# Fetch of expert outputs as steps of an attention pipeline, and context groups ahead of x groups

## The chip, the cores and the metric

The kernel runs on one core of a Trainium2 chip. The metric is the device time of one execution in microseconds, the median of the runs.

## The reference, cut to what matters

Tokens are 64 sequences x 64 positions x 128 features (4096 rows, 32 tiles of 128 rows). All is float32.

```python
x = x + tanh(g_xattn[0]) * cross_attention(_layernorm(x), ctx)      # 16 heads of 8, blocks of 64
h = _layernorm(x)
# _L0_ffn_ref, two layers:
h = h + _attn(_ln(h, ...)) ; h = h + _token_moe(_ln(h, ...))        # layer 0: the 2 best of 8 experts of each token
h = h + _attn(_ln(h, ...)) ; h = h + _seq_moe(_ln(h, ...))          # layer 1: the 2 best of 8 experts of each sequence
x = x + tanh(g_ffn[0]) * h
# _L1_xattn_ref, the recurrence: gates of [q, k, v] = [x, ctx, ctx], decay matrix, heads, group norm
x = x + tanh(g_xattn[1]) * recurrence(_layernorm(x), ctx)
x = x + tanh(g_ffn[1]) * int8_linear(_layernorm(x))
```

## The kernel before

All activations of the 4096 rows stay in SBUF, and the stages run one behind the other, each over 32 tiles. An attention stage is a software pipeline: each engine runs a list of (lag, step), and in iteration i the step with lag k works on tile i - k; semaphores order the engines. The token experts of layer 0 run in 71 turns of 128 rows; their outputs go to a DRAM tensor (`y_rows`), and each token's two rows are gathered from there by GpSimd with indirect DMAs (`fetch`), two for each tile, into two SBUF regions. VectorE adds them with their weights into `inner` (`combine`, `combine_second`) and takes the row statistics of all 32 tiles (`row_stats`); then the second self-attention begins, whose first step on VectorE is the normalisation (`norm_step`). Later, before the recurrence, TensorE transposes groups of four tiles of the context and of normalised x, ScalarE evacuates them, and TensorE multiplies both with the gates' weights (`gates_group`); the context groups are loaded into two buffers, each when the transposes of the group two before it are done.

Of the kernel before, what the change touches and what calls it, by code (L numbers as in the profile page):

```python
# [14 lines left out]
NT = TOK // P  # L15
# [33 lines left out]
NEG = -1e30  # L49
MAGIC = 12582912.0  # L50

ROW0_PAIRS = 3.0
# [53 lines left out]

SEAM = 4


# [44 lines left out]
def build(nc, A, out):  # L154
    with ExitStack() as ctx:
# [195 lines left out]
        pt_ready pts_ready yt_ready yts_ready o_ready recip_ready y_ready outp_ready x_updated bias_added  # L351
        pre_tr pre_sb logits_ps logits_sb route_link route_exp mask_ready rank_ps slot_link onehots_ready inv_used rows_known xa_stored turn_tr turn_x turn_w1 turn_w2 turn_hid turn_gelu turn_out turn_y first_added xg0_loaded xg1_loaded xg2_loaded xg3_loaded y0_stored y1_stored y2_stored y3_stored in0_loaded in1_loaded in2_loaded in3_loaded hmean_ready seqlog_ready
        place_ps place_link tables_ready w1s_ready w2s_ready hs_ready quad_hid quad_gelu quad_out quad_added
        rows_ps rows_added
        xg_tr cg_tr xg_sb cg_sb gates_ps gates_sb gate_link gexp_ready gln_ready
        csum_ps avec_ready adiag_ready a_ready d_ready ctil_ready qcopy_ready col_ready sum_ready cent_ready sqsum_ready gained negmd_ready emd_ready
        vb16_ready gn_link square_ready gve_ready gstd_ready nbias_ready late_loaded x0_loaded x1_loaded x2_loaded x3_loaded inner_ready biased fin_link qb_ready amax_ready amrow_ps
        amrow_done scale_ps scale_ready q8_ready q8t_ps q8t_ready acc8_ready o1_ready o3_ready xb_ready
# [7 lines left out]
        y_stored = [S["y0_stored"], S["y1_stored"], S["y2_stored"], S["y3_stored"]]  # L366
        in_loaded = [S["in0_loaded"], S["in1_loaded"], S["in2_loaded"], S["in3_loaded"]]

# [3 lines left out]
        EARLY = 20  # L372
        CH_CROSS, CH_EARLY, CH_LATE, CH_PRE0, CH_SELF1, CH_PRE1, CH_MLSTM, CH_NORM1 = range(8)

# [6 lines left out]

        UPD = {"x": 0, 0: NT, 1: 4 * NT, "m": 5 * NT}
        NCHUNK = 4
# [71 lines left out]
        def _(sp):  # L455
# [47 lines left out]

            sp.wait_ge(S["x_updated"], UPD[0] + NT + 2 * NT)
            expert_load(1)
# [23 lines left out]
        def _(pool):  # L529
# [97 lines left out]
            def kbd_step(base):  # L627
                def fn(t, par):

                    pool.wait_ge(S["qk_ready"], base + t + 1)  # L630
                    for g in range(SPT):
                        i = pool.tensor_tensor(km[:, par, g, :, :],  # L632
                                               kts[:, par, g:g + 1, :].to_broadcast([P, 8, SEQ]),
                                               kmask[:, :, :], ALU.mult)
                    i.then_inc(S["kbd_ready"], 1)
                return fn
# [18 lines left out]

            def fetch(t):

                for c, dst in enumerate((y_first, y_second)):
                    pool.indirect_dma_start(tile(dst, t), None, y_d, bass.IndirectOffsetOnAxis(slot_of[:, c, t:t + 1], 0)  # L659
                                            ).then_inc(in_loaded[t // (NT // 4)], 16)  # L660

# [8 lines left out]
            for b in range(XBUFS):  # L670
                pool.wait_ge(y_stored[b], 16 * len(range(b, NTURN, XBUFS)))
            for t in range(NT):
                fetch(t)
            pipeline(pool, [(2, kbd_step(ATT[1])), (3, bias_step(1))])
            def second_weights(t, par):
# [67 lines left out]
        def _(act):  # L743
# [122 lines left out]
            def row_std(k, a=0, b=NT, twice=False):  # L866

                act.wait_ge(S["vare_ready"], k + 1)
                n_ = 2 if twice else 1
                nc.scalar.activation(stds[:, 0:n_, a:b], vares[:, 0:n_, a:b], ACT.Sqrt).then_inc(S["std_ready"], 1)  # L870

# [14 lines left out]
            pipeline(act, [(1, turn_affine), (2, turn_gelu, XBUFS)], NTURN)  # L886
            row_std(CH_SELF1)
            pipeline(act, [step for step in attention(1, 1) if step])
            row_std(CH_PRE1)
# [26 lines left out]

            row_std(CH_MLSTM)
            for g in range(NB):
                act.wait_ge(S["cg_tr"], g + 1)
                nc.scalar.copy(inner[:, g * BLK:(g + 1) * BLK], (ps_o, ps_v)[g % 2][:, :]).then_inc(S["cg_sb"], 1)  # L920
                act.wait_ge(S["xg_tr"], g + 1)
                nc.scalar.copy(h_t[:, g * BLK:(g + 1) * BLK], (ps_x, ps_a)[g % 2][:, :]).then_inc(S["xg_sb"], 1)
# [46 lines left out]

            act.wait_ge(S["nbias_ready"], 3)  # L970
            for t in range(NT):
# [22 lines left out]
        def _(pe):  # L994
# [4 lines left out]
            def mm(o, a, b, start=True, stop=True):  # L999
                return nc.tensor.matmul(o, a, b, start=start, stop=stop, skip_group_check=True)  # L1000
# [264 lines left out]

            def gates_group(g):

                pe.wait_ge(S["cg_sb"], g + 1)
                pe.wait_ge(S["xg_sb"], g + 1)
                for t in range(g * SUB, (g + 1) * SUB):  # L1270
                    mm(ps_t[:, t * 16:(t + 1) * 16], tile(inner, t), wg_t[:, 1, :], False, False)
                    i = mm(ps_t[:, t * 16:(t + 1) * 16], tile(h_t, t), wg_t[:, 0, :], False, True)
                return i
# [3 lines left out]
            for g in range(NB + 1):  # L1277
                if g < NB:
                    context_group(g)
                    x_group(g)  # L1280
                if g:
                    i = gates_group(g - 1)
            i.then_inc(S["gates_ps"], 1)
# [79 lines left out]
        def _(dve):  # L1363
            V = nc.vector

            def sums_step(src, need=None, base=0):

                def sums(t, par):
                    if need:

                        dve.wait_ge(S[need], base + t + 1)
                    V.bn_stats(stats[:, bass.ds(t, 1), :].rearrange("p a s -> p (a s)"), tile(src, t)
                               ).then_inc(S["bn_done"], 1)
                return sums

            def row_means(k, need, a=0, b=NT, twice=False):

# [7 lines left out]
                c = slice(a, b)  # L1385
                dve.wait_ge(S["bn_done"], need)
                even, odd = stats[:, c, 1], stats[:, c, 4]
# [11 lines left out]

            def row_rstd(k, a=0, b=NT, twice=False):  # L1400
                n_, c = (2 if twice else 1), slice(a, b)
                dve.wait_ge(S["std_ready"], k + 1)
                V.reciprocal(rstds[:, 0:n_, c], stds[:, 0:n_, c]).then_inc(S["rstd_ready"], 1)
                dve.wait_ge(S["rstd_ready"], k + 1)
                if twice:
                    V.scalar_tensor_tensor(nbias[:, c], mean[:, c], -1.0, rstd[:, c], ALU.mult, ALU.mult
                                           ).then_inc(S["nbias_ready"], 1)
# [204 lines left out]

            def combine(t):

                V.scalar_tensor_tensor(tile(inner, t), tile(y_first, t), tw1[:, t:t + 1], tile(inner, t),
                                       ALU.mult, ALU.add).then_inc(S["x_updated"], 1)

            def combine_second(t):

                dve.wait_ge(S["x_updated"], UPD[0] + NT + 2 * (t // 4 * 4) + min(4, NT - t // 4 * 4) + t % 4)  # L1620
                V.scalar_tensor_tensor(tile(inner, t), tile(y_second, t), tw2[:, t:t + 1], tile(inner, t),
                                       ALU.mult, ALU.add).then_inc(S["x_updated"], 1)

# [38 lines left out]

            for q in range(0, NT, 4):
                dve.wait_ge(in_loaded[q // (NT // 4)], 16 * 2 * (NT // 4))
                for t in range(q, q + 4):
                    combine(t)
                for t in range(q, q + 4):
                    combine_second(t)
                for t in range(q, q + 4):
                    dve.wait_ge(S["x_updated"], UPD[0] + NT + 2 * q + 4 + t - q + 1)  # L1670
                    sums_step(inner)(t, 0)

            row_stats(CH_SELF1, 4 * NT)
            pipeline(dve, attention(1, inner, inner, SELF1, rstd, 1.0))
            dve.wait_ge(S["x_updated"], UPD[1] + NT)
            dve.wait_ge(S["pool_const"], CONSTS[3])
            row_stats(CH_PRE1, 5 * NT)
            for g in range(NB + 2):
# [93 lines left out]
            def m_bias(g):  # L1772
# [4 lines left out]
                                ).then_inc(S["xb_ready"], 1)  # L1777
            row_stats(CH_MLSTM, 6 * NT)
            for g in range(NB + 1):
# [101 lines left out]
            pipeline(dve, [(0, sums_step(x_res))], unroll=8)  # L1881
            row_stats(CH_NORM1, 7 * NT)
            V.scalar_tensor_tensor(nbias[:, :], mean[:, :], -1.0, rstd[:, :], ALU.mult, ALU.mult
# [69 lines left out]
```

## Time and profile before

| what | value |
|---|---|
| median of 3 runs | 1274.37 us (1271.04 to 1277.46) |
| profiled execution, its own time | 1265.2 us |
| its span | 1263.5 us |
| busy of the span: TensorE, VectorE, ScalarE, GpSimd | 78%, 66%, 55%, 46% |
| first fetch issued; first tile's normalisation; last add of the second self-attention starts | 582.17; 672.74; 838.60 us |
| VectorE busy, 720 to 780 us (second self-attention) | 58.33 of 60 us |
| TensorE busy, 600 to 650 us | 0 of 50 us |
| recurrence's preparation: first context transposes; first x transposes; last gate matmul starts | 1038.03; 1047.89; 1083.72 us |

In rows, the columns are: engine or line, operation, tiles written <- read, shapes, count, busy time and mean ns of one, and the idle time of the engine ahead of them with what ended it. POOL is GpSimd, DVE VectorE, ACT ScalarE, PE TensorE and PEld its weight loads. `h_all` and `w` are the two regions that the fetched rows go to.

### The profile page before, as it was taken

The page shows a single profiled execution, that of the slowest core. Times are in us where ns is not written, and L with a number is a line of the kernel's source. Part 1 is how long each engine was busy: PE and PEld are TensorE (multiplying, and loading weights), DVE is VectorE, ACT ScalarE, POOL GpSimd, SP SyncE. Part 2 cuts the span into 40 slices and gives each one's busy share as a digit, 9 for nine tenths or more (in the row PEclk, how much of TensorE's full clock was granted, in tenths as well). Part 3 has the DMA queues.
Part 4 walks back from the last instruction along what each step waited for, and adds up shares of the span by engine and source line. Part 5 has one row for each costly group of instructions (what it writes and reads, how often), then busy time and mean ns, then how long its engine had stood idle before and what let it go on. Part 6 is the DMA issues. An engine that isn't in the chain of part 4 may idle for free.

```text
span 1263.5 us, 30781 instructions
## 1 busy us (share of the span) xinstructions
PE 980.7 (78%) x9835; PEld 759.3 (60%) x9835; DVE 836.2 (66%) x1984; ACT 700.8 (55%) x1780; POOL 584.5 (46%) x804
## 2 busy tenths in 40 slices
PE   4999998999974899993005999965999978899503
PEld 2677676677674799993003777744777758555301
DVE  4599998999848566661425999976222245389874
ACT  2577677878730177772004777743555522588643
POOL 6355544655620255554773666612333310378423
PEclk9899999999965599997556999966999995699855
DMA  4000040000020022221214000000000001011102
GB/s 124 12 13 15 15 137 2 2 0 0 1 67 0 17 67 64 65 65 47 53 52 134 2 0 0 1 2 0 0 0 0 0 25 50 7 47 44 30 0 67
DMA packets 51918, 38.74 MB, mean 31 GB/s; under 512 B 6072, under 2 KB 45476, under 8 KB 51860
## 3 DMA queue, kind: packets, MB, share of 16 engines
q1 hardware_dynamic: 46956, 28.88, 7.8%
q0 software_dynamic: 4320, 8.86, 2.7%
q8 instruction: 33, 0.54, 0.2%
q10 hardware_dynamic: 584, 0.26, 0.1%
q14 instruction: 25, 0.20, 0.1%
HBM read 29.13 MB, written 8.85 MB: 30 GB/s over the span
## 4 chain that ended last, share of the span: by engine, by line
PE 48%; DVE 12%; issue 11%; ACT 9%; POOL 7%; POOLq 7%; DVEq 3%; DMA 2%; SPq 1%; ACTq 0%
PE ps_s L1000 9%; PE ps_o L1000 8%; PE ps_t L1084 7%; PE ps_v L1000 6%; PE ps_a L1000 5%; PE ps_t L1000 5%; POOLq L688 5%; POOL h_all L659 2%; POOL w L659 2%; ACT work L811 2%; POOL work L689 2%; DVEq L1599 2%; PE ps_v L1104 1%; POOLq L678 1%; PE ps_x L1039 1%
## 5 line engine op out<-in xcount | busy, mean ns | idle before, releaser
L632 POOL TENSOR_TENSOR kbd<-kts,kmask 128x512 f32<-128x512 f32 x192 | 240.9, 1276 | 223.1 <-ACT qts L797 140.8
L652 POOL DMA_INDIRECT xg<-x_rows,row_from x71 | 73.5, 1036 | 137.8 <-DVE slot_of L1592 70.1
L819 ACT COPY probs_t<-ps_t 128x1024 f32<-128x1024 f32 x96 | 97.2, 1012 | 68.4 <-PE ps_t L1084 68.4
L1427 DVE TENSOR_REDUCE rowmax<-ps_s 128x16 f32<-128x1024 f32 x96 | 116.5, 1213 | 17.0 <-PE ps_s L1000 16.9
L1000 PE MATMUL ps_s<-kbd,qts 64*64 64x512 f32 (+1 forms) x1024 | 124.6, 559 | 0.2 <-issue 0.2
L1430 DVE TENSOR_TENSOR work<-ps_s,rowmax 128x1024 f32<-128x1024 f32 x96 | 117.6, 1225 | 3.3
L1000 PE MATMUL ps_o<-vst,probs_t 128*64 128x18 f32 x3072 | 108.5, 214 | 5.3 <-ACT probs_t L819 5.3
L1000 PEld LDWEIGHTS ps_o<-vst,probs_t 128*64 128x64 f32 x3072 | 98.9, 139 | 17.6 <-ACT probs_t L819 6.9
L1039 PE MATMUL ps_x<-ident,xn 128*128 128x128 f32 x96 | 31.1, 323 | 100.8 <-DVE xn L1418 100.8
L1084 PE MATMUL ps_t<-ident,work 128*128 128x128 f32 x768 | 103.5, 279 | 7.2 <-ACT work L811 5.7
L811 ACT ACTIVATE work<-work 128x1024 f32<-128x1024 f32 x96 | 100.9, 1051 | 1.3 <-DVE work L1430 1.2
L1084 PEld LDWEIGHTS ps_t<-ident,work 128*128 128x128 f32 x768 | 87.0, 143 | 14.6 <-ACT work L811 14.5
L1000 PE MATMUL ps_s<-work 128*128 128x128 f32 (+1 forms) x440 | 81.7, 331 | 16.8 <-POOL work L689 13.5
L689 POOL COPY work<-h_all 128x64 f32 x152 | 38.8, 257 | 116.0 <-issue 113.2
L1000 PEld LDWEIGHTS ps_s<-work 128*128 128x128 f32 x440 | 65.0, 198 | 30.2 <-POOL work L689 14.4
L1000 PE MATMUL ps_t<-work 128*128 128x128 f32 (+1 forms) x432 | 76.2, 320 | 4.5 <-POOL work L689 4.0
L870 ACT ACTIVATE stds<-vares 128x32 f32<-128x32 f32 (+2 forms) x8 | 1.8, 230 | 137.6 <-DVE vares L1397 137.6
L1039 PEld LDWEIGHTS ps_x<-ident,xn 128*128 128x128 f32 x96 | 13.7, 143 | 107.0 <-DVE xn L1418 101.5
L1000 PE MATMUL ps_v<-probs_t,work 128*128 128x256 f32 (+1 forms) x280 | 63.6, 399 | 11.4 <-DVE probs_t L1581 11.4
L1000 PEld LDWEIGHTS ps_t<-work 128*128 128x128 f32 x432 | 62.7, 195 | 15.4 <-POOL work L689 11.2
L1418 DVE TENSOR_SCALAR xn<-x_res,mean,rstds 128x128 f32 (+1 forms) x64 | 67.4, 1055 | 0.4 <-PE ps_x L1039 0.3
L1000 PEld LDWEIGHTS ps_v<-probs_t,work 128*128 128x128 f32 x280 | 56.2, 255 | 16.0 <-DVE probs_t L1581 11.9
(370 smaller groups left out, 2382.2 us busy)
## 6 DMA issues: line engine op xcount, KB each, us to landing
y_rows<-work SPq DMA_DIRECT2D x71, 64.0 KB, 1.6
w<-in_L_ffn_e_w_dram SPq DMA_DIRECT2D x2, 2048.0 KB, 8.6
ctx_dup<-in_ctx_dram SPq DMA_DIRECT2D x64, 64.0 KB, 2.3
x_res<-in_x_dram SPq DMA_DIRECT2D x4, 512.0 KB, 6.6
ctx_in<-in_ctx_dram SPq DMA_DIRECT2D x32, 64.0 KB, 1.8
x_rows<-h_all SPq DMA_DIRECT2D x1, 2048.0 KB, 9.2
work<-in_ctx_dram SPq DMA_DIRECT2D x8, 256.0 KB, 2.7
out_dram<-work SPq DMA_DIRECT2D x16, 128.0 KB, 1.8
```

Source lines behind the costliest of these rows:

```text
L632: i = pool.tensor_tensor(km[:, par, g, :, :], kts[:, par, g:g + 1, :].to_broadcast([P, 8, SEQ]), kmask[:, :, :], ALU.mult)
L652: pool.indirect_dma_start(xg[:, t % XBUFS, :], None, x_d, bass.IndirectOffsetOnAxis(row_from[:, t:t + 1], 0)).then_inc(xg_loaded[t % XBUFS ...
L688: q = pool.value_load(col_of[0:1, bass.ds(QUAD * t + g, 1)], min_val=0, max_val=TOK + QN - SEQ)
L689: i = pool.tensor_copy(hs[:, par, g * SEQ:(g + 1) * SEQ], h_all[:, bass.ds(q, SEQ)])
L811: nc.scalar.activation(probs[:, par, :], shifted[:, par, :], ACT.Exp, scale=HD ** -0.5).then_inc(S["probs_ready"], 1)
L819: nc.scalar.copy(probs_t[:, par, :], ps_t[:, :]).then_inc(S["pts_ready"], 1)
L1000: return nc.tensor.matmul(o, a, b, start=start, stop=stop, skip_group_check=True)
L1039: nc.tensor.transpose(ps_x[:, 0:P], xn[:, par, :], ident[:, :]).then_inc(S["xt_ready"], 1)
L1084: i = nc.tensor.transpose(ps_t[:, j * P:(j + 1) * P], probs[:, par, j * P:(j + 1) * P], ident[:, :])
L1418: V.tensor_scalar(xn[:, par, :], tile(src, t), mean[:, bass.ds(t, 1)], scale[:, bass.ds(t, 1)], ALU.subtract, ALU.mult).then_inc(S["xn_rea ...
L1427: V.tensor_reduce(rowmax[:, par, :], s3, AXX, ALU.max).then_inc(S["max_ready"], 1)
L1430: V.tensor_tensor(shifted[:, par, :].rearrange("p (h k) -> p h k", k=SEQ), s3, rowmax[:, par, :].unsqueeze(2).to_broadcast([P, HEADS, SEQ] ...
```

## The change

The fetch of a tile, its two adds and its statistics become steps of the second self-attention's pipeline, on GpSimd and VectorE. `fetch` has lag 0, the adds lags 4 and 5, the statistics lag 6, and the attention's own steps are all moved back by 15 (`LEAD`). Fetches have 16 semaphores, and a fetch waits for the second add of the tile 15 before it. The statistics are finished in four groups of eight tiles, each with a square root on ScalarE. The normalisation's step is ScalarE's (`normalise`). The loops of the three engines are written out instead of rolled. The load of layer 1's experts waits for the last second add as before. In the recurrence's preparation all eight context groups (transposes, evacuation, gate matmuls) come ahead of all x groups, and the square root of that stage's statistics stands behind the context copies on ScalarE.

```diff
@@ -48,6 +48,11 @@
 EPS = 1e-5
 NEG = -1e30
 MAGIC = 12582912.0
+
+GROUP = 8
+NGROUP = NT // GROUP
+LEAD = GROUP + 7
+RING = 16
 
 ROW0_PAIRS = 3.0
 
@@ -105,6 +110,26 @@
 
 
 SEAM = 4
+
+def straight(steps, hooks=(), n=NT):
+
+    hooks = dict(hooks)
+    for i in range(n + max(step[0] for step in steps)):
+        if i in hooks:
+            hooks[i]()
+        for step in steps:
+            t = i - step[0]
+            if 0 <= t < n:
+                step[1](t, t % 2, *(t % buffers for buffers in step[2:]))
+
+def later(steps, lag):
+
+    return [(step[0] + lag,) + tuple(step[1:]) for step in steps if step]
 
 
 def chained(eng, segments, hooks=(), n=NT, unroll=4):
...
@@ -501,7 +527,7 @@
                 sp.dma_start(y_d[bass.ds(t * TURN, TURN), :], ty[:, slot_, :]).then_inc(y_stored[slot_], 16)
             pipeline(sp, [(0, turn_store, XBUFS)], NTURN)
 
-            sp.wait_ge(S["x_updated"], UPD[0] + NT + 2 * NT)
+            sp.wait_ge(S["second_done"], NT)
             expert_load(1)
 
             def group_load(g):
@@ -653,11 +679,12 @@
                                         bass.IndirectOffsetOnAxis(row_from[:, t:t + 1], 0)
                                         ).then_inc(xg_loaded[t % XBUFS], 16)
 
-            def fetch(t):
-
+            def fetch(t, par):
+
+                seen(pool, S["second_done"], t - RING + 1)
                 for c, dst in enumerate((y_first, y_second)):
                     pool.indirect_dma_start(tile(dst, t), None, y_d, bass.IndirectOffsetOnAxis(slot_of[:, c, t:t + 1], 0)
-                                            ).then_inc(in_loaded[t // (NT // 4)], 16)
+                                            ).then_inc(fetched[t % RING], 16)
 
             routing_constants()
             chained(pool, [[(2, kbd_step(ATT["x"])), None], [(2, kbd_step(ATT[0])), (4, bias_step(0))]])
@@ -669,9 +696,7 @@
             pool.wait_ge(S["turn_out"], NTURN)
             for b in range(XBUFS):
                 pool.wait_ge(y_stored[b], 16 * len(range(b, NTURN, XBUFS)))
-            for t in range(NT):
-                fetch(t)
-            pipeline(pool, [(2, kbd_step(ATT[1])), (3, bias_step(1))])
+            straight(later([(2, kbd_step(ATT[1])), (3, bias_step(1))], LEAD) + [(0, fetch)])
             def second_weights(t, par):
 
                 seen(pool, S["quad_out"], t - 1)
...
@@ -884,8 +910,17 @@
                 pre_affine(g)
             route_exp(0, P, NT)
             pipeline(act, [(1, turn_affine), (2, turn_gelu, XBUFS)], NTURN)
-            row_std(CH_SELF1)
-            pipeline(act, [step for step in attention(1, 1) if step])
+            def normalise(t, par):
+
+                if t % GROUP == 0:
+                    act.wait_ge(S["nbias_ready"], 2 + t // GROUP + 1)
+                seen(act, S["xt_ready"], TB[1] + t - 1)
+                nc.scalar.activation(xn[:, par, :], tile(inner, t), ACT.Identity, bias=nbias[:, t:t + 1],
+                                     scale=rstd[:, t:t + 1]).then_inc(S["xn_ready"], 1)
+
+            straight(later(attention(1, 1), LEAD) + [(LEAD, normalise)],
+                     {GROUP * g + LEAD - 1: lambda g=g: row_std(CH_SELF1 + g, GROUP * g, GROUP * (g + 1))
+                      for g in range(NGROUP)})
             row_std(CH_PRE1)
             for g in range(NB):
                 seq_affine(g)
@@ -914,10 +949,11 @@
             act.wait_ge(S["tables_ready"], 1)
             pipeline(act, [(2, quad_gelu), (0, first_weights)], NQUAD, 2)
 
-            row_std(CH_MLSTM)
             for g in range(NB):
                 act.wait_ge(S["cg_tr"], g + 1)
                 nc.scalar.copy(inner[:, g * BLK:(g + 1) * BLK], (ps_o, ps_v)[g % 2][:, :]).then_inc(S["cg_sb"], 1)
+            row_std(CH_MLSTM)
+            for g in range(NB):
                 act.wait_ge(S["xg_tr"], g + 1)
                 nc.scalar.copy(h_t[:, g * BLK:(g + 1) * BLK], (ps_x, ps_a)[g % 2][:, :]).then_inc(S["xg_sb"], 1)
 
...
@@ -1263,12 +1299,16 @@
                                             ident[:, :])
                 i.then_inc(S["xg_tr"], 1)
 
-            def gates_group(g):
+            def context_gates(g):
 
                 pe.wait_ge(S["cg_sb"], g + 1)
+                for t in range(g * SUB, (g + 1) * SUB):
+                    mm(ps_t[:, t * 16:(t + 1) * 16], tile(inner, t), wg_t[:, 1, :], False, False)
+
+            def x_gates(g):
+
                 pe.wait_ge(S["xg_sb"], g + 1)
                 for t in range(g * SUB, (g + 1) * SUB):
-                    mm(ps_t[:, t * 16:(t + 1) * 16], tile(inner, t), wg_t[:, 1, :], False, False)
                     i = mm(ps_t[:, t * 16:(t + 1) * 16], tile(h_t, t), wg_t[:, 0, :], False, True)
                 return i
 
@@ -1277,9 +1317,13 @@
             for g in range(NB + 1):
                 if g < NB:
                     context_group(g)
+                if g:
+                    context_gates(g - 1)
+            for g in range(NB + 1):
+                if g < NB:
                     x_group(g)
                 if g:
-                    i = gates_group(g - 1)
+                    i = x_gates(g - 1)
             i.then_inc(S["gates_ps"], 1)
 
             pe.wait_ge(S["gate_link"], 2)
...
@@ -1610,16 +1654,17 @@
                 V.tensor_tensor(ty[:, slot_, :], (ps_o, ps_v)[par][:, 0:D], tb2s[:, slot_, :], ALU.add
                                 ).then_inc(S["turn_y"], 1)
 
-            def combine(t):
-
+            def combine_first(t, par):
+
+                dve.wait_ge(fetched[t % RING], 32 * (t // RING + 1))
                 V.scalar_tensor_tensor(tile(inner, t), tile(y_first, t), tw1[:, t:t + 1], tile(inner, t),
-                                       ALU.mult, ALU.add).then_inc(S["x_updated"], 1)
-
-            def combine_second(t):
-
-                dve.wait_ge(S["x_updated"], UPD[0] + NT + 2 * (t // 4 * 4) + min(4, NT - t // 4 * 4) + t % 4)
+                                       ALU.mult, ALU.add).then_inc(S["first_done"], 1)
+
+            def combine_second(t, par):
+
+                dve.wait_ge(S["first_done"], t + 1)
                 V.scalar_tensor_tensor(tile(inner, t), tile(y_second, t), tw2[:, t:t + 1], tile(inner, t),
-                                       ALU.mult, ALU.add).then_inc(S["x_updated"], 1)
+                                       ALU.mult, ALU.add).then_inc(S["second_done"], 1)
 
             for q in range(4):
                 dve.wait_ge(x_loaded[q], 16)
@@ -1660,21 +1705,17 @@
             dve.wait_ge(S["rows_known"], 1)
             pipeline(dve, [(3, turn_bias, XBUFS), (0, turn_weights, XBUFS)], NTURN)
 
-            for q in range(0, NT, 4):
-                dve.wait_ge(in_loaded[q // (NT // 4)], 16 * 2 * (NT // 4))
-                for t in range(q, q + 4):
-                    combine(t)
-                for t in range(q, q + 4):
-                    combine_second(t)
-                for t in range(q, q + 4):
-                    dve.wait_ge(S["x_updated"], UPD[0] + NT + 2 * q + 4 + t - q + 1)
-                    sums_step(inner)(t, 0)
-
-            row_stats(CH_SELF1, 4 * NT)
-            pipeline(dve, attention(1, inner, inner, SELF1, rstd, 1.0))
+            hooks = {}
+            for g in range(NGROUP):
+                a, b = GROUP * g, GROUP * (g + 1)
+                hooks[a + LEAD - 1] = lambda k=CH_SELF1 + g, a=a, b=b: row_means(k, b, a, b, False, "stats_done")
+                hooks[a + LEAD] = lambda k=CH_SELF1 + g, a=a, b=b: row_rstd(k, a, b, False, True)
+            attend = attention(1, inner, inner, SELF1, rstd, 1.0)
+            straight(later([attend[0]] + attend[2:], LEAD)
+                     + [(4, combine_first), (5, combine_second), (6, sums_step(inner, "second_done", 0, "stats_done"))], hooks)
             dve.wait_ge(S["x_updated"], UPD[1] + NT)
             dve.wait_ge(S["pool_const"], CONSTS[3])
-            row_stats(CH_PRE1, 5 * NT)
+            row_stats(CH_PRE1, 4 * NT)
             for g in range(NB + 2):
                 if g < NB:
                     seq_norm(g)
...
```

## Rows read from the trace of the kernel before

**Rows 1.** Groups by line and form, 582 to 672 us; busy, then idle.

```profile
L659 POOL DMA_INDIRECT w<-y_rows,slot_of x32 | 30.3, 948 | 9.8 <-issue 9.8
L1615 DVE SCALAR_TENSOR_TENSOR inner_all<-h_all,tw,inner_all 128x128 f32<-128x128 f32 x32 | 9.0, 344 | 63.2 <-DMA w<-y_rows,slot_of 63.2
```

**Rows 2.** The same view, 700 to 800 us: masking, normalisation, bias.

```profile
L632 POOL TENSOR_TENSOR kbd<-kts,kmask 128x512 f32<-128x512 f32 x44 | 55.3, 1279 | 38.9 <-ACT qts L797 38.9
L1418 DVE TENSOR_SCALAR xn<-inner_all,mean,rstds 128x128 f32 x22 | 29.3, 1331 | 0.0
L645 POOL TENSOR_TENSOR inner_all<-inner_all,obias 128x128 f32 x21 | 9.7, 461 | 0.0
```

**Rows 3.** Timeline (start, us): drain of the self-attention; first x transposes of the preparation.

```profile
827.01 0.29 DVE L1443 TENSOR_TENSOR y<-ps_o,recip 128x128 f32<-128x128 f32 x1
827.95 1.23 DVE L1427 TENSOR_REDUCE rowmax<-ps_s 128x16 f32<-128x1024 f32 x1 [0.64 <-PE ps_s L1000]
...
831.56 0.29 DVE L1443 TENSOR_TENSOR y<-ps_o,recip 128x128 f32<-128x128 f32 x1
...
1047.89 1.12 PE L1262 MATMUL ps_x<-ident,work 128*128 128x128 f32 x4 [9.21 <-DVE work L1769]
```

More of the change, by code:

```diff
@@ L351, in build @@
         pt_ready pts_ready yt_ready yts_ready o_ready recip_ready y_ready outp_ready x_updated bias_added
-        pre_tr pre_sb logits_ps logits_sb route_link route_exp mask_ready rank_ps slot_link onehots_ready inv_used rows_known xa_stored turn_tr turn_x turn_w1 turn_w2 turn_hid turn_gelu turn_out turn_y first_added xg0_loaded xg1_loaded xg2_loaded xg3_loaded y0_stored y1_stored y2_stored y3_stored in0_loaded in1_loaded in2_loaded in3_loaded hmean_ready seqlog_ready
+        pre_tr pre_sb logits_ps logits_sb route_link route_exp mask_ready rank_ps slot_link onehots_ready inv_used rows_known xa_stored turn_tr turn_x turn_w1 turn_w2 turn_hid turn_gelu turn_out turn_y first_added xg0_loaded xg1_loaded xg2_loaded xg3_loaded y0_stored y1_stored y2_stored y3_stored hmean_ready seqlog_ready
         place_ps place_link tables_ready w1s_ready w2s_ready hs_ready quad_hid quad_gelu quad_out quad_added
@@ L356, in build @@
         csum_ps avec_ready adiag_ready a_ready d_ready ctil_ready qcopy_ready col_ready sum_ready cent_ready sqsum_ready gained negmd_ready emd_ready
-        vb16_ready gn_link square_ready gve_ready gstd_ready nbias_ready late_loaded x0_loaded x1_loaded x2_loaded x3_loaded inner_ready biased fin_link qb_ready amax_ready amrow_ps
+        vb16_ready gn_link square_ready gve_ready gstd_ready nbias_ready late_loaded x0_loaded x1_loaded x2_loaded x3_loaded inner_ready stats_done first_done second_done biased fin_link qb_ready amax_ready amrow_ps
         amrow_done scale_ps scale_ready q8_ready q8t_ps q8t_ready acc8_ready o1_ready o3_ready xb_ready
@@ L366, in build @@
         y_stored = [S["y0_stored"], S["y1_stored"], S["y2_stored"], S["y3_stored"]]
-        in_loaded = [S["in0_loaded"], S["in1_loaded"], S["in2_loaded"], S["in3_loaded"]]
+        fetched = [sem("fetched%d" % t) for t in range(RING)]
         CROSS, SELF0, PRE0, SELF1, PRE1, MLSTM, NORM1 = (k * NT for k in range(7))
         EARLY = 20
-        CH_CROSS, CH_EARLY, CH_LATE, CH_PRE0, CH_SELF1, CH_PRE1, CH_MLSTM, CH_NORM1 = range(8)
+        CH_CROSS, CH_EARLY, CH_LATE, CH_PRE0, CH_SELF1 = range(5)
+        CH_PRE1, CH_MLSTM, CH_NORM1 = (CH_SELF1 + NGROUP + k for k in range(3))
         AT_MEANS, AT_ROOT, AT_RSTD = NT - 2, NT - 1, NT
@@ L380, in build @@
         TB = {"x": 0, 0: NT, 1: 2 * NT}
-        UPD = {"x": 0, 0: NT, 1: 4 * NT, "m": 5 * NT}
+        UPD = {"x": 0, 0: NT, 1: 2 * NT, "m": 3 * NT}
         NCHUNK = 4
@@ L968, in _ @@
             row_std(CH_NORM1)
-            act.wait_ge(S["nbias_ready"], 3)
+            act.wait_ge(S["nbias_ready"], 2 + NGROUP + 1)
             for t in range(NT):
@@ L1364, in _, with sums_step @@
             V = nc.vector
-            def sums_step(src, need=None, base=0):
+            def sums_step(src, need=None, base=0, done="bn_done"):
                 def sums(t, par):
@@ L1372, in sums, with row_means @@
                     V.bn_stats(stats[:, bass.ds(t, 1), :].rearrange("p a s -> p (a s)"), tile(src, t)
-                               ).then_inc(S["bn_done"], 1)
+                               ).then_inc(S[done], 1)
                 return sums
-            def row_means(k, need, a=0, b=NT, twice=False):
+            def row_means(k, need, a=0, b=NT, twice=False, done="bn_done"):
                 n = [STAT_LINKS * k]
@@ L1385, in row_means @@
                 c = slice(a, b)
-                dve.wait_ge(S["bn_done"], need)
+                dve.wait_ge(S[done], need)
                 even, odd = stats[:, c, 1], stats[:, c, 4]
@@ L1398, in row_means, with row_rstd @@
                 assert n[0] == STAT_LINKS * (k + 1)
-            def row_rstd(k, a=0, b=NT, twice=False):
+            def row_rstd(k, a=0, b=NT, twice=False, bias=False):
                 n_, c = (2 if twice else 1), slice(a, b)
@@ L1404, in row_rstd @@
                 dve.wait_ge(S["rstd_ready"], k + 1)
-                if twice:
+                if twice or bias:
                     V.scalar_tensor_tensor(nbias[:, c], mean[:, c], -1.0, rstd[:, c], ALU.mult, ALU.mult
@@ L1777, in m_bias @@
                                 ).then_inc(S["xb_ready"], 1)
-            row_stats(CH_MLSTM, 6 * NT)
+            row_stats(CH_MLSTM, 5 * NT)
             for g in range(NB + 1):
@@ L1881, in _ @@
             pipeline(dve, [(0, sums_step(x_res))], unroll=8)
-            row_stats(CH_NORM1, 7 * NT)
+            row_stats(CH_NORM1, 6 * NT)
             V.scalar_tensor_tensor(nbias[:, :], mean[:, :], -1.0, rstd[:, :], ALU.mult, ALU.mult
```

## The prediction

> Where the change acts, GpSimd bounds the kernel first and VectorE second. From 582 to 664 us TensorE and ScalarE stand still while GpSimd issues 64 gathers, one every (30.3 + 9.8) / 32 = 1.25 us, and VectorE waits 63 us for them [rows 1]. Then 32 iterations of attention run at 4.7 us each, with VectorE busy 97% of the time.
>
> The change lets the attention start behind the first 15 fetch steps. It also moves the normalisation from VectorE, where it takes 1.33 us beside GpSimd's masking [rows 2], to ScalarE. I give that move little, because the scores have one PSUM buffer: in the drain, with no normalisation left, VectorE still takes 831.56 - 827.01 = 4.55 us an iteration and waits for the scores [rows 3].
>
> The sum, from the first fetch: 17 iterations that are fetches only, at 2.5 us, 42.5 us; 15 in which GpSimd has two fetches, two maskings and a bias, 2.5 + 2 x 1.28 + 0.46 = 5.5 us [rows 1, 2], with a little for waits 5.6, 84 us; 22 for the rest and the drain at about 4.45, 98 us. Four statistics groups in place of one put root-table loads and a short chain into ScalarE's stream; I allow 5 us. That makes 229 us where 256.7 us stood, 27.5 saved. None of this is off the path: everything after waits for the last add.
>
> In the recurrence's preparation TensorE waits 9.2 us for the first normalised x [rows 3]. Context groups fill that, but the root of the statistics now stands behind all eight context copies on ScalarE, so most of the 9.2 us comes back as a later start of x; I count 1 to 2 us.
>
> The strongest way to the other side: the gathers and the maskings slow each other, so that the 15 mixed iterations take over 7.5 us, and each group's root stops the pipeline for a whole iteration; the time then is about 1285 us.
>
> I predict 1246 us, with 1231 to 1262 as the range; faster by over 0.5% 0.87, within 0.5% 0.08, slower 0.05.

## The result and the profile after

The changed kernel takes 1242.09 us (median of 4 runs, 1240.96 to 1244.81), the kernel before 1273.34 us in the same comparison (1271.04 to 1277.46): ratio 0.9754, 95% interval 0.9723 to 0.9786, faster by 31 us. The time before varies more than the time after: over all comparisons of this study its executions lie between 1269.56 and 1284.02 us, and the profiled execution of before (1265.2 us, span 1263.5) is shorter than every one of them. So the two traces differ by only 20.4 us. A second look at the stages comes from the first experiment, whose profiled execution took 1272.08 us; it differs from the kernel before in the place of one normalisation alone.

| stretch, us | before | experiment "normalisation moved" | after |
|---|---|---|---|
| first fetch to statistics behind the second self-attention | 582.17 to 839.36: 257.2 | 577.96 to 841.88: 263.9 | 582.48 to 827.73: 245.3 |
| from there to the statistics of the preparation (layer 1's experts) | 198.5 | 199.2 | 195.6 |
| from there to the evacuation of the gates (the preparation) | 1037.87 to 1084.35: 46.5 | 1041.11 to 1090.69: 49.6 | 1023.34 to 1063.80: 40.5 |
| span | 1263.5 | 1270.2 | 1243.1 |

The windows of the changed kernel's fetch and attention: the columns are the stretch and its length, then busy time and instructions of TensorE, weight loads, VectorE, ScalarE and GpSimd, the granted clock, the DMA share and GB/s. The first stretch has fetches alone, the second goes from the first tile's masking to the sixteenth's, the third to the last add.

```profile
582.48:624.70 42.22, 2.73 (x14) 1.81 (x14) 13.09 (x51) 2.59 (x8) 32.15 (x34) 0.52 0.19 52
624.70:727.70 103.00, 81.01 (x901) 57.64 (x903) 80.36 (x133) 63.08 (x134) 73.35 (x75) 0.80 0.08 21
727.70:827.30 99.60, 90.86 (x1267) 67.22 (x1265) 74.37 (x140) 75.45 (x159) 50.91 (x52) 0.94 0.14 43
```

TensorE works for only 2.7 of the first 42 us; before, it stood still for 90. The middle stretch is the dear one: 15 iterations at 6.87 us on average, the first of which takes 8.5 us.

The groups by line of the changed kernel, 640 to 715 us, that is inside that middle stretch.

```profile
L658 POOL TENSOR_TENSOR kbd<-kts,kmask 128x512 f32<-128x512 f32 x23 | 29.5, 1305 | 15.1 <-ACT qts L822 15.0
L1666 DVE SCALAR_TENSOR_TENSOR inner_all<-w,tw,inner_all 128x128 f32<-128x128 f32 x11 | 16.9, 1538 | 0.0
L1660 DVE SCALAR_TENSOR_TENSOR inner_all<-h_all,tw,inner_all 128x128 f32<-128x128 f32 x11 | 7.4, 670 | 0.0
```

The first add of a tile took 344 ns on average before [rows 1], and the second one about the same; here they take 670 and 1538 ns, and GpSimd waits 15 us for queries. The timeline shows how (start, duration, then the instruction): GpSimd first, then VectorE.

```profile
673.07 2.66 POOL L658 TENSOR_TENSOR kbd<-kts,kmask 128x512 f32<-128x512 f32 x2 [0.90 <-ACT qts L822]
...
678.55 2.50 POOL L658 TENSOR_TENSOR kbd<-kts,kmask 128x512 f32<-128x512 f32 x2
...
686.22 2.56 POOL L658 TENSOR_TENSOR kbd<-kts,kmask 128x512 f32<-128x512 f32 x2 [2.36 <-ACT qts L822]
```

```profile
673.23 1.37 DVE L1666 SCALAR_TENSOR_TENSOR inner_all<-w,tw,inner_all 128x128 f32<-128x128 f32 x1
...
678.10 0.34 DVE L1660 SCALAR_TENSOR_TENSOR inner_all<-h_all,tw,inner_all 128x128 f32<-128x128 f32 x1
678.36 3.25 DVE L1666 SCALAR_TENSOR_TENSOR inner_all<-w,tw,inner_all 128x128 f32<-128x128 f32 x1
681.54 0.28 DVE L1416 BATCH_NORM_STATS2 stats<-inner_all 128x6 f32<-128x128 f32 x1
...
686.34 0.29 DVE L1498 SCALAR_TENSOR_TENSOR inner_all<-ps_v,inner_all 128x128 f32<-128x128 f32 x1 [1.45 <-PE ps_v L1036]
686.54 1.09 DVE L1660 SCALAR_TENSOR_TENSOR inner_all<-h_all,tw,inner_all 128x128 f32<-128x128 f32 x1
```

The second add at 673.23 ends with the first of the two maskings. The one at 678.36 ends at 681.61, when both maskings and the bias behind them (GpSimd, 681.02 to 681.47) are over. The add at 686.34 has one operand in PSUM (`ps_v`); it starts 0.12 us into a masking and takes 0.29 us, while the first add behind it, with both operands in SBUF, takes 1.09 us beside the same masking. The form with `ps_v` takes 0.27 to 0.29 us everywhere in the trace, beside a masking or not.

Once the fetches are over, a tile takes 796.02 - 791.33 = 4.69 us, as it did in the kernel before. TensorE is busy for all of these 4.69 us, at a granted clock of 1.00, and VectorE for 3.39 of them.

```profile
791.33 0.29 DVE L1487 TENSOR_TENSOR y<-ps_o,recip 128x128 f32<-128x128 f32 x1
...
796.02 0.29 DVE L1487 TENSOR_TENSOR y<-ps_o,recip 128x128 f32<-128x128 f32 x1
```

The timeline of the preparation, TensorE's first.

```profile
1027.08 0.65 PE L1290 MATMUL ps_o<-ident,work 128*128 128x128 f32 x4 [1.19 <-DMA work<-in_ctx_dram]
...
1039.69 3.43 PE L1036 MATMUL ps_t<-wg_t,inner_all 128*128 128x16 f32 x16
1043.66 1.12 PE L1298 MATMUL ps_x<-ident,work 128*128 128x128 f32 x4 [0.53 <-DVE work L1810]
```

```profile
1039.93 0.59 ACT L954 COPY inner_all<-ps_v 128x512 f32<-128x512 f32 x1 [1.87 <-PE ps_v L1290]
1040.54 1.28 ACT L896 ACT_TABLE_LOAD   x1
1041.83 0.23 ACT L896 ACTIVATE stds<-vares 128x32 f32<-128x32 f32 x1
```

The 9.2 us for which TensorE waited for x [rows 3] are filled with context groups. What is left is 1.19 us for a load and 0.53 us for x, since the last context gates (3.43 us) cover nearly all of ScalarE's way to the root.

### The profile page after: what moved, and what is told of

Read it like the earlier page. It is cut to its first block, busy times and chain, and to the rows that moved or that the text cites. A ratio compares the mean times of both kernels' runs of the same rounds, so it can differ in the third digit from the quotient of the medians.

```text
span 1243.1 us, 30490 instructions
## 1 busy us (share of the span) xinstructions
PE 1000.3 (80%) x9835; PEld 772.5 (62%) x9835; DVE 834.7 (67%) x1980; ACT 723.2 (58%) x1821; POOL 587.8 (47%) x804
## 4 chain that ended last, share of the span: by engine, by line
PE 49%; DVE 14%; issue 11%; ACT 10%; POOLq 7%; POOL 3%; DMA 2%; SPq 1%; another core or an unknown queue 1%; DVEq 1%; ACTq 0%
PE ps_s L1036 9%; PE ps_o L1036 9%; PE ps_t L1120 7%; PE ps_v L1036 6%; PE ps_t L1036 6%; PE ps_a L1036 5%; POOLq L713 4%; ACT work L836 2%; POOL work L714 2%; DVE inner_all L1666 2%; PE ps_v L1140 1%; POOLq L703 1%; ACT vst L827 1%; DVE rowmax L1471 1%
## 5 line engine op out<-in xcount | busy, mean ns | idle before, releaser
L1036 PE MATMUL ps_s<-kbd,qts 64*64 64x512 f32 (+1 forms) x1024 | 127.7, 571 | 0.2 <-issue 0.2
L1120 PE MATMUL ps_t<-ident,work 128*128 128x128 f32 x768 | 108.3, 287 | 7.3 <-ACT work L836 5.7
L836 ACT ACTIVATE work<-work 128x1024 f32<-128x1024 f32 x96 | 100.9, 1051 | 1.4 <-DVE work L1474 1.2
L1120 PEld LDWEIGHTS ps_t<-ident,work 128*128 128x128 f32 x768 | 91.1, 148 | 15.8 <-ACT work L836 15.7
L714 POOL COPY work<-h_all 128x64 f32 x152 | 39.0, 259 | 113.3 <-issue 110.9
L1036 PEld LDWEIGHTS ps_s<-work 128*128 128x128 f32 x440 | 65.0, 198 | 28.0 <-POOL work L714 12.2
L1140 PEld LDWEIGHTS ps_v<-ident,y 128*128 128x128 f32 x96 | 13.6, 141 | 106.1 <-DVE y L1487 104.4
L1036 PEld LDWEIGHTS ps_t<-work 128*128 128x128 f32 x432 | 63.3, 196 | 13.6 <-POOL work L714 9.1
L736 POOL TENSOR_TENSOR work<-cw,delta 128x512 f32<-128x512 f32 x32 | 33.4, 1044 | 63.0 <-DVE cw L1838 60.9
```

The lines of the kernel that those rows point to most:

```text
L714: i = pool.tensor_copy(hs[:, par, g * SEQ:(g + 1) * SEQ], h_all[:, bass.ds(q, SEQ)])
L736: pool.tensor_tensor(adiag[:, par, :, :], avec[:, bass.ds(t, 1), :].rearrange("p a h -> p (a h)").unsqueeze(2).to_broadcast([P, MH, SEQ]), ...
L836: nc.scalar.activation(probs[:, par, :], shifted[:, par, :], ACT.Exp, scale=HD ** -0.5).then_inc(S["probs_ready"], 1)
L1120: i = nc.tensor.transpose(ps_t[:, j * P:(j + 1) * P], probs[:, par, j * P:(j + 1) * P], ident[:, :])
```

## The experiments

The first four ran on one chip with the kernel before (1275.55 us, 19 runs), the last two on one chip with it (1273.25 us, 7 runs).

**Normalisation moved, nothing else.** In the kernel before (VectorE also computes once, in 0.19 us, what the activation adds):

```diff
-            pipeline(act, [step for step in attention(1, 1) if step])
+            pipeline(act, [step for step in attention(1, 1) if step] + [(0, normalise)])
...
-            pipeline(dve, attention(1, inner, inner, SELF1, rstd, 1.0))
+            attend = attention(1, inner, inner, SELF1, rstd, 1.0)
+            pipeline(dve, [attend[0]] + attend[2:])
```

> The kernel before with one part of the change alone: the normalisation of the second self-attention on ScalarE instead of VectorE. Fetches, statistics and preparation as before. If the gain comes from the overlap of fetches and attention (theory), the 32 iterations keep their 4.7 us, since the scores' single buffer sets them, and the time stays within 3 us of the kernel before. If it comes from taking 1.33 us an iteration off VectorE (rival), the kernel is 10 us or more faster, up to 32 x 1.33 = 42 us.

Measured: 1273.78 us, ratio 0.9999 (0.9970 to 1.0029). Its groups by line, 720 to 820 us:

```profile
L1439 DVE TENSOR_TENSOR work<-ps_s,rowmax 128x1024 f32<-128x1024 f32 x22 | 26.9, 1224 | 0.8
L1436 DVE TENSOR_REDUCE rowmax<-ps_s 128x16 f32<-128x1024 f32 x21 | 25.7, 1225 | 13.6 <-PE ps_s L1009 13.6
L1449 DVE RECIPROCAL recip<-ps_o 128x16 f32<-128x16 f32 x22 | 5.7, 257 | 12.2 <-PE ps_o L1009 12.2
```

The same 100 us as windows, the kernel before first (busy time of TensorE, weight loads, VectorE, ScalarE, GpSimd; then the granted clock):

```profile
720.00:820.00 100.00, 100.00 (x1444) 74.28 (x1441) 96.61 (x148) 76.53 (x170) 62.63 (x65) 1.00 0.00 0
```

```profile
720.00:820.00 100.00, 100.00 (x1468) 74.12 (x1470) 72.64 (x131) 85.66 (x194) 62.70 (x64) 1.00 0.00 0
```

VectorE is busy 72.6 of these 100 us, where it was busy 96.6 before, and the number of tiles in them is the same. The time taken off it has turned into waits for TensorE (13.6 and 12.2 us). The rival falls: VectorE's 97% was no bound.

What is the bound is TensorE, and not the scores' one buffer, as the expectation has it. TensorE is busy for the whole 100 us in both kernels. With the normalisation moved, VectorE has read the scores by 762.27 (761.05 + 1.22), but TensorE writes the next ones only at 763.14, right behind its matmuls for `ps_o`:

```profile
761.05 1.22 DVE L1439 TENSOR_TENSOR work<-ps_s,rowmax 128x1024 f32<-128x1024 f32 x1
```

```profile
762.10 1.11 PE L1009 MATMUL ps_o<-vst,probs_t 128*64 128x18 f32 x32
763.14 0.41 PE L1009 MATMUL ps_s<-causal,identb 64*64 64x512 bf16 x4
```

This distance is 0.86 to 0.92 us for every tile between 700 and 820 us, and 0.32 to 0.39 us in the kernel before: the buffer was free each time before TensorE came to it.

**Preparation put back.** In the changed kernel, context and x groups alternate again and the root stands ahead of both:

```diff
+            row_std(CH_MLSTM)
             for g in range(NB):
                 act.wait_ge(S["cg_tr"], g + 1)
                 ...
-            row_std(CH_MLSTM)
-            for g in range(NB):
                 act.wait_ge(S["xg_tr"], g + 1)
```

> The changed kernel with the recurrence's preparation put back as before (context and x groups alternate, root ahead of them). The two traces give 46.5 us from the first statistics to the gates' evacuation before and 40.5 us after, so the theory expects 6 us more than the changed kernel, about 1248 us. The rival of the prediction (the later root gives most of it back) expects 1 to 2 us more.

Measured: 1252.77 us, ratio 0.9834 (0.9781 to 0.9887), 10.7 us above the changed kernel by medians. In its trace the preparation takes 46.5 us (1023.02 to 1069.51), 6.0 more than in the changed kernel's, as in the two traces compared. The rest of the 10.7 us is not in that stage, and its own executions spread over 8.5 us (1246.78 to 1255.25). So the preparation is worth about 6 us by the traces; 1 to 2 us was too little. The same trace shows how far a single one can be trusted: its fetch and attention, with the instructions of the changed kernel, take 249.0 us and not 245.3.

**Group roots left out.** In the changed kernel, for the four groups alone:

```diff
-                dve.wait_ge(S["std_ready"], k + 1)
-                V.reciprocal(rstds[:, 0:n_, c], stds[:, 0:n_, c]).then_inc(S["rstd_ready"], 1)
+                if bias:
+                    dve.wait_ge(S["vare_ready"], k + 1)
+                    V.reciprocal(rstds[:, 0, c], vares[:, 0, c]).then_inc(S["rstd_ready"], 1)
```

> The changed kernel without the square roots of the four statistics groups: VectorE takes the reciprocal of variance + eps in place of the reciprocal of its root, so ScalarE has no root, no table loads and no wait for VectorE in the pipeline; the normalised values of layer 1's attention are scaled otherwise. Theory: each of the three groups inside the pipeline stops it for 5 to 7 us, so the kernel becomes 12 to 19 us faster, about 1226 us. Rival: the mixed iterations are long because VectorE's adds stand behind GpSimd's masking; then at most 3 us are gained.

Measured: 1245.37 us, ratio 0.9771 (0.9728 to 0.9813): no gain. The second adds of its VectorE, 640 to 715 us, and those of the kernel with the preparation put back, which has the roots and the changed kernel's attention:

```profile
L1668 DVE SCALAR_TENSOR_TENSOR inner_all<-w,tw,inner_all 128x128 f32<-128x128 f32 x11 | 19.5, 1777 | 0.0
```

```profile
L1657 DVE SCALAR_TENSOR_TENSOR inner_all<-w,tw,inner_all 128x128 f32<-128x128 f32 x10 | 19.0, 1904 | 0.0
```

The theory of the roots falls. The mean of 1777 ns is above the changed kernel's 1538, but leaving the roots out did not bring that: with the roots in place it is 1904 in the other trace. The 15 mixed iterations take 100.9 us in both of these traces, without the roots and with them, and 103.0 in the changed kernel's.

**No overlap.** In the changed kernel:

```diff
-LEAD = GROUP + 7
+LEAD = NT + 7
```

> The changed kernel with LEAD = 39 in place of 15: the attention starts when all 32 tiles are fetched, added and measured, all else as in the changed kernel (normalisation on ScalarE, four groups with their roots inside the attention, new preparation). If the overlap is what brings the gain, the time is 20 us or more above the changed kernel, 1260 us or more. If the normalisation's move brings it, the time is within 5 us of the changed kernel.

Measured: 1271.39 us, ratio 0.9969 (0.9944 to 0.9994), 29.3 us above the changed kernel. Its windows (fetch, then attention):

```profile
582.42:664.00 81.58, 0.00 (x0) 0.00 (x0) 23.77 (x85) 0.00 (x0) 60.71 (x64) 0.51 0.19 52
664.00:853.00 189.00, 159.89 (x2176) 116.36 (x2176) 126.46 (x239) 140.09 (x300) 93.58 (x96) 0.92 0.07 23
```

Fetch to statistics takes 271.0 us (582.42 to 853.39) against 245.3 with the overlap and 257.2 before. So the overlap is worth 25.7 us in the traces, and the rest of the fetch's change costs 13.8 us. GpSimd's maskings show where: beside a pace of 4.7 us a tile, the pairs of intervals at the three inner groups are 8.5 + 6.0, 7.2 + 6.0 and 7.6 + 7.3 us, 14.4 us too much together. VectorE's timeline at the first of them:

```profile
695.84 0.16 DVE L1432 TENSOR_TENSOR half_gap<-stats 128x8 f32<-128x8 f32 x1
696.04 1.21 DVE L1433 TENSOR_TENSOR mean<-stats 128x8 f32<-128x8 f32 x1
697.28 1.19 DVE L1434 TENSOR_SCALAR mean<-mean 128x8 f32<-128x8 f32 x1
698.50 0.37 DVE L1435 SCALAR_TENSOR_TENSOR half_gap<-half_gap 128x8 f32<-128x8 f32 x1
...
704.60 1.09 DVE L1450 SCALAR_TENSOR_TENSOR nbias<-mean,rstds 128x8 f32<-128x8 f32 x1
```

Instructions on eight columns that take 0.16 to 0.2 us alone take 1.2 us here, beside two maskings (695.94 to 698.44), also the one at 697.28, which reads a single tensor.

**Adds moved ahead of the maximum.** In the changed kernel:

```diff
-            straight(later([attend[0]] + attend[2:], LEAD)
-                     + [(4, combine_first), (5, combine_second), (6, sums_step(...))], hooks)
+            attend = later([attend[0]] + attend[2:], LEAD)
+            adds = [(4, combine_first), (5, combine_second), (6, sums_step(...))]
+            straight(attend[:1] + adds + attend[1:], hooks)
```

> The changed kernel with one thing moved: in each iteration VectorE's two adds and their statistics stand right behind y and ahead of the scores' maximum, instead of at the iteration's end. Theory: at the end they meet GpSimd's masking and wait for it (1.54 us a second add where 0.35 us is enough, up to 3.26 us), so the 15 iterations that have both take 103 us and not 84. Moved, they run beside the fetches: the second add falls to 0.6 us or less, the 15 iterations to 90 us or less, the time to 1232 us or less. Rival: the wait is a symptom and the three group roots set the length; then the time stays within 3 us of the changed kernel, or rises by up to 15 x 0.9 = 13 us, as the scores' buffer is freed later.

Measured: 1230.59 us, ratio 0.9657 (0.9610 to 0.9704), 11.5 us below the changed kernel. Its groups by line, 640 to 715 us, and its window from the first to the sixteenth masking:

```profile
L1660 DVE SCALAR_TENSOR_TENSOR inner_all<-h_all,tw,inner_all 128x128 f32<-128x128 f32 x13 | 15.4, 1185 | 0.0
L1666 DVE SCALAR_TENSOR_TENSOR inner_all<-w,tw,inner_all 128x128 f32<-128x128 f32 x13 | 6.6, 510 | 0.0
```

```profile
620.40:712.40 92.00, 74.40 (x919) 53.26 (x919) 73.82 (x130) 64.48 (x138) 73.10 (x75) 0.86 0.09 22
```

Not all was as I expected: the wait did not vanish but went to the first add (1185 ns), which starts beside the second masking. Yet no add waits for both maskings now (the longest takes 1.49 us), and away from the groups the iteration takes 5.4 us, GpSimd's own sum, with no wait of GpSimd for queries between 665 and 692 us. The 15 iterations take 91.8 us (620.42 to 712.21) and not 103.0; 90 was expected.

**Both.** The adds moved and the group roots left out, with the two edits above.

> Both at once: the adds moved ahead of the maximum, and the four group roots left out (reciprocal of variance + eps in place of the reciprocal of its root, so layer 1's attention is scaled otherwise). Leaving the roots out alone gained nothing, as VectorE's waits behind the masking took their place. If the two causes hide each other, the fourth corner is the fast one: 10 to 14 us below the kernel with the adds moved, since the roots cost 3.9 to 5.2 us each where the attention ran without fetches. If the roots cost nothing in this pipeline, it equals the kernel with the adds moved.

Measured: 1232.97 us, ratio 0.9673 (0.9628 to 0.9717), no faster than with the adds moved alone. By the traces it is 2.9 us shorter between first fetch and statistics (229.2 against 232.2 us), which is less than the 3.7 us between two traces of one and the same attention. The pairs of intervals at the three inner groups are 8.0 + 7.1, 7.4 + 5.4 and 8.7 + 4.8 us; with the roots they are 8.9 + 6.0, 8.3 + 6.0 and 7.7 + 7.2 us. Beside a pace of 5.4, 5.4 and 4.7 us that is 10.4 us too much without the roots and 13.1 with them. So the groups do stop the pipeline, and most of the stop stays when ScalarE has no part in them. The 10 to 14 us that were expected of the roots did not come; whether they cost 3 us or nothing, these runs do not tell.

## Why the prediction came out near the time, and which of its steps missed

**Main cause.** The kernel is faster because the second self-attention starts behind 15 tiles' gathers instead of 32. With the attention held back until all 32 tiles were there, and all else as in the changed kernel, it took 1271.4 us and not 1242.1: the overlap is worth 29 us. The gain of 31 us is not this alone. The new order of the preparation brings some 6 us and layer 1's experts 3 us, and the statistics in four groups cost some 14 us, which the held-back kernel pays too.

**The forecast 1246 us against 1242.1 measured.** It lies within the range (1231 to 1262), but in part by luck: its errors offset each other. Between the first gather and the last add it had 27.5 us of gain; the two traces show 12. In the preparation it had 1 to 2 us; the traces show 6. Layer 1's experts, not touched, take 3 us less (198.5 and 195.6 us in the traces), and every variant of the changed kernel shows that. And the profiled execution of before was 8 to 10 us faster than the kernel's usual time: in a trace of that kernel with the normalisation alone moved to ScalarE, at 1272 us, the fetch and attention took 263.9 instead of 257.2 us and the preparation 49.6 instead of 46.5 us. Taken against that one, the gains are 19, 9 and 4 us, together about the 31 measured. These are single traces, and two of one and the same attention differ by 3.7 us.

**Fetches alone, 17 iterations at 2.5 us: right.** 42.2 us measured, 42.5 forecast.

**Iterations with fetch and masking, 5.6 us each: this step missed.** The prediction added up GpSimd's work, two gathers, two maskings and a bias, and took VectorE to keep up. They took 6.87 us, 103 us in place of 84. VectorE's adds of the fetched rows read two operands from SBUF, and beside a masking of GpSimd they wait until it is over, at times until both maskings of the tile and the bias behind them are: 1.54 us for a second add that took 0.36 us alone. The delay goes on to TensorE (between 640 and 715 us it waits 14.4 us for `y`, the attention's output, from VectorE), to ScalarE's queries and so to GpSimd's next masking, which waits 15.0 us for them. TensorE's granted clock is 0.73 of full between 650 and 675 us, where TensorE is busy 19.85 of 25 us. With the adds moved within VectorE's iteration, nothing else changed, the kernel took 1230.6 us, and the 15 iterations 91.8 us; away from the statistics groups each took 5.4 us, the sum of GpSimd's work as forecast. What is left above 84 us is the first iteration, 8.5 to 8.7 us in every kernel with the overlap, and the statistics groups. The Trainium skill, in "GPSIMD Engine Reference", Specifications, says that GpSimd's SBUF interfaces are shared with VectorE and that it contends with VectorE's instructions in a 2-port perf mode or with two SBUF inputs. The traces agree: the add with one operand in PSUM stays at 0.29 us beside a masking, where the add with both in SBUF takes 1.09 us.

The prediction had the sign of it at hand. The normalisation took 1.33 us beside the masking and 0.30 us ahead of it. It took that for a cost to be removed, and not for a wait that the new adds would meet.

**Four statistics groups, 5 us: this term was too small, and its reason wrong.** It blamed the square roots' table loads, with a short chain. The three groups inside the pipeline cost 14.4 us with all fetches ahead, and 13.1 us with the adds moved. Without the roots 10.4 us are left. In the changed kernel itself, leaving out the roots alone gained nothing (1245.4 us): the 15 mixed iterations then took 100.9 us, and 100.9 us too in a trace of the same attention with its roots. What stands in the traces at each stop is VectorE's chain of seven small dependent instructions, ahead of the attention's output `y` that TensorE waits for; its first ones stand 1 to 3 us behind the masking, and the chain takes 3.6 to 4.4 us there, where it takes 1.4 us beside fetches. That the chain makes the larger part of the stop is read from this; no run leaves the chain out.

These lines are of the changed kernel at its second group: the first small instruction of the chain on VectorE, then ScalarE, which has its table ready 1.74 us before it gets the variances, and which loads the other table back ahead of its next exponential.

```profile
648.91 2.94 DVE L1432 TENSOR_TENSOR half_gap<-stats 128x8 f32<-128x8 f32 x1
```

```profile
650.35 1.28 ACT L896 ACT_TABLE_LOAD   x1
653.37 0.21 ACT L896 ACTIVATE stds<-vares 128x8 f32<-128x8 f32 x1 [1.74 <-DVE vares L1441]
...
659.09 1.28 ACT L836 ACT_TABLE_LOAD   x1
660.38 1.06 ACT L836 ACTIVATE work<-work 128x1024 f32<-128x1024 f32 x1
```

**Normalisation off VectorE, worth little: right, but the reason given does not hold.** Moved alone in the kernel before, it changed nothing (ratio 0.9999, 0.9970 to 1.0029). VectorE went from 96.6 to 72.6 us busy in 100 and waited for TensorE instead. The prediction's reason was that the scores have one PSUM buffer, which VectorE must read before TensorE may write it again. A tile took 4.69 us with and without the move because TensorE had work for all of it: it was busy 100 of 100 us in both kernels, at a granted clock of 1.00, and began the next scores 0.3 us (before) and 0.9 us (moved) after VectorE had read the last ones. The prediction had read its 4.55 us in the drain, where TensorE is busy only 3.33 us of them and waits for ScalarE's copy.

**Rest and drain, 98 us: right in size.** 99.6 us, of which the third group's stop is about 4.5.

**Preparation, 1 to 2 us: too small.** The prediction reckoned that the root, now behind all eight context copies, would give most of TensorE's 9.2 us of waiting back. It cost 1.28 us of table load and 0.23 us of root, nearly all of it covered by the last context gates; TensorE waited 0.53 us for x. Put back alone, the kernel took 1252.8 us, and the stage 46.5 us again in place of 40.5.

**The way to the other side did not come.** It had the gathers and the maskings slowing each other, and mixed iterations of over 7.5 us. They took 6.87 us, and neither was slowed: beside the other work a gather took 0.94 to 0.99 us (0.95 alone) and a masking 1.31 us on average (1.28 before). What was slowed were VectorE's adds.

**What stays open.** Layer 1's experts run 3 us faster with the same instructions. The chain of work there runs through GpSimd, which issues 152 copies of the experts' inputs: without waiting for anything that the trace shows, it stands 113.2 us ahead of them in the kernel before, and 110.9 us in the changed one. Why is not known. Of the 10.7 us between the kernels with and without the new preparation, the traces place 6.0 in the stage and 3.7 in the attention, whose instructions are the same. And of the 6.7 us by which the fetch and attention are longer with the normalisation alone moved (263.9 in place of 257.2), 6.0 lie between the last gather's issue and the statistics (15.4 in place of 9.4 us): VectorE stands 4.59 us ahead of one add there, while no DMA moves anything between 660 and 670 us.

## What to carry to other kernels

When work is moved beside another stage, add up each engine's work, but also look for instructions that share something with a neighbour: an instruction whose mean is four times its length elsewhere is waiting while it counts as busy. Their place within the engine's iteration is then worth as much as their number; here one reordering brought 11.5 us more. And before an engine with 97% busy time is taken for the bound, look at the others: here TensorE had no idle time at all in the same stretch, and taking work off VectorE brought nothing. Whether a buffer holds the pace can be read from the trace as well: compare the end of its last read with the start of the next write. A single profiled execution can be 8 us off a kernel's usual time, so a stage's gain is better read from two traces of each kernel.

## What the runs showed of the hardware that was not expected

- A wait of VectorE behind GpSimd's elementwise work does not depend on the size of VectorE's instruction: a `tensor_tensor` on eight columns took 2.94 us in the changed kernel and 0.17 us where GpSimd was fetching. Indirect DMAs issued by GpSimd did not slow it: the adds beside them took 0.34 to 0.35 us.
- VectorE's waiting add is not always let in between two instructions of GpSimd. One add that started 0.2 us ahead of the two maskings took 3.25 us and ended when both and the bias behind them were over; others ended with one masking (1.35 to 1.37 us).
- The square roots showed no cost in this pipeline. Left out alone: 3.3 us slower by medians, within the spread. Left out with the adds moved: 2.4 us slower than with the adds moved alone, again within the spread. ScalarE had loaded the root's table before the variances came.
- A table load took 1.28 us, with no gap ahead of it or behind it: one starts at 650.35 us, where the activation ahead ends at 650.33, and one starts at 659.09 and is followed by an activation at 660.38. The Trainium skill, in "ScalarE: Activation LUTs", What ACT_TABLE_LOAD costs, has about 1283 ns for the load, which the trace shows too, and about 1380 ns more for a drain; in this trace that second part does not appear as time between ScalarE's instructions.
